# A 6 MB load split by batch between the copies of the alignment's choices

### Which function is being tuned?

```python
def _align_one(small, large):                  # small: context 1500x128, large: layernorm(x) 56x128
    D = _pairwise_euclidean(small, large)
    R = _dtw_cost(D)                           # r = d_ij + min(up, left, diag)
    i_idx, j_idx, valid = _backtrack(R, T_small, T_large)   # argmin(diag, up, left) at each step
    contrib = small[i_idx] * valid[:, None]
    return jnp.zeros((T_large, d)).at[j_idx].add(contrib)
...
x = x + tanh(g_xattn[0]) * align(ctx_1024, layernorm(x))
x = x + tanh(g_ffn[0]) * switch_ffn(layernorm(x))
x = x + tanh(g_xattn[1]) * cross_attention(layernorm(x), ctx_1024, mask)
x = x + tanh(g_ffn[1]) * grouped_moe(layernorm(x))
```

### What was edited?

The one load of `nat[0]` becomes eight, one for each batch of the half (750 KB each), issued after the copies of groups 0 to 7. The wait of TensorE for them counts eight transfers. The copies of the last group are written as four for SyncE and whatever is beyond four for ScalarE; the last group has four.

```diff
             sp.wait_ge(d_half, 2 * NU)
-            sp.dma_start(nat[0][0:KC], ctx.rearrange("b (p c) d -> p b c d", c=NC)[:, 0:8]).then_inc(in_nat, 16)
-            for t0, t1 in groups:
+            rows_of = ctx.rearrange("b (p c) d -> p b c d", c=NC)
+            for i, (t0, t1) in enumerate(groups[:-1]):
                 sp.wait_ge(v_u, t1 // 2)
                 for k, a, n, j in columns_of(t0, t1):
                     sp.dma_start(Vcol[k::NBLK, j:j + n, :],
                                  Rv[k::NBLK, a:a + n, 1:SW]).then_inc(v_put, 16)
+                if i < 8:
+                    sp.dma_start(nat[0][0:KC, i], rows_of[:, i]).then_inc(in_nat, 16)
+            sp.wait_ge(v_u, groups[-1][1] // 2)
+            for k, a, n, j in list(columns_of(*groups[-1]))[:4]:
+                sp.dma_start(Vcol[k::NBLK, j:j + n, :],
+                             Rv[k::NBLK, a:a + n, 1:SW]).then_inc(v_put, 16)
             sp.wait_ge(v_put, 16 * puts)
...
-            pe.wait_ge(in_nat, 16)
+            pe.wait_ge(in_nat, 128)
...
             for t in range(SLOTS, SLOTS + 3):
                 wave(t)
+            act.wait_ge(v_u, groups[-1][1] // 2)
+            for k, a, n, j in list(columns_of(*groups[-1]))[4:]:
+                act.dma_start(Vcol[k::NBLK, j:j + n, :],
+                              Rv[k::NBLK, a:a + n, 1:SW]).then_inc(v_put, 16)
             act.wait_ge(in_small, 16)
```

### What does the profiler show before the change?

How to read it: one execution, slowest core, us unless ns; L and a number is a source line. 1 busy time by engine, 2 the same in 40 slices (tenths; PEclk the granted TensorE clock), 3 DMA queues, 4 the chain that set the end, 5 groups by cost and what they waited for, 6 DMA issues and landing times.

```text
span 540.5 us, 7106 instructions
## 1 busy us (share of the span) xinstructions
PE 374.7 (69%) x2427; PEld 241.2 (45%) x2427; DVE 339.5 (63%) x979; ACT 212.0 (39%) x374; POOL 78.8 (15%) x88
## 2 busy tenths in 40 slices
PE   1599486688983060000697999986788757999996
PEld 0244233344440040000494676763576545577664
DVE  4643168799992288888665233948889064754553
ACT  2278265678874030000451433331378523222221
POOL 9000013244441000000000000000576200000000
PEclk9999796555555585555698599995699865999999
DMA  9969788633455533310005600000000000000001
GB/s 276 381 211 296 190 197 181 157 129 136 155 152 131 130 141 131 133 68 0 1 2 171 250 1 1 1 1 0 1 2 2 2 3 0 2 1 0 1 1 34
DMA packets 36024, 49.62 MB, mean 92 GB/s; under 512 B 4239, under 2 KB 33408, under 8 KB 35600
## 3 DMA queue, kind: packets, MB, share of 16 engines
q1 hardware_dynamic: 35984, 49.12, 30.3%
HBM read 37.94 MB, written 5.88 MB: 81 GB/s over the span
## 4 chain that ended last, share of the span: by engine, by line
PE 41%; DVE 31%; DMA 9%; ACT 7%; SPq 6%; issue 5%; POOL 1%; DVEq 0%; ACTq 0%; POOLq 0%
PE PS L606 10%; SPq L398 6%; PE PS L616 5%; DVE mrow L1060 4%; PE PS L578 4%; DMA dist<-CA 4%; PE PS L775 4%; DVE R L1040 4%; PE PS L777 4%; DVE mrow L1062 4%; PE PS L495 3%; DVE PS L1028 3%; PE PS L502 2%; PE PS L731 2%; DVE e L1066 2%
## 5 line engine op out<-in xcount | busy, mean ns | idle before, releaser
L1128 DVE SCALAR_TENSOR_TENSOR X<-PS,sm,X 128x128 f32<-128x128 f32 x128 | 36.0, 343 | 35.8 <-PE PS L606 35.6
L511 PEld LDWEIGHTS PS<-R,cst 128*128 128x128 f32 x138 | 33.3, 299 | 49.0 <-DVE R L1040 38.7
L436 POOL TENSOR_TENSOR diff<-R 128x188 f32<-128x188 f32 x70 | 35.0, 499 | 115.3 <-DVE PS L1033 114.6
L511 PE MATMUL PS<-R,cst 128*128 128x1 f32 x138 | 38.8, 350 | 15.0 <-DVE R L1040 8.3
L1040 DVE TENSOR_TENSOR_SCAN R<-PS,R 128x188 f32<-128x188 f32 x70 | 42.1, 602 | 5.3 <-ACT R L818 5.3
L564 PE MATMUL PS<-HS,cst 128*128 128x456 f32 x4 | 3.4, 1008 | 58.2 <-DVE HS L1072 58.2
L495 PE MATMUL PS<-CA,cst 128*64 128x376 f32 x128 | 29.4, 539 | 20.7 <-ACT CA L805 12.7
L447 POOL TENSOR_TENSOR CA<-CA,mrun 112x2000 f32<-112x2000 f32 x8 | 28.2, 3531 | 102.8 <-DVE mrun L1214 102.8
L1019 DVE TENSOR_SCALAR CA<-PS,st 128x376 f32<-128x376 f32 x32 | 19.3, 609 | 36.9 <-PE PS L502 24.7
L965 ACT ACTIVATE CA<-PS 128x448 f32<-128x448 f32 x32 | 17.4, 544 | 57.8 <-PE PS L777 54.6
L884 ACT ACTIVATE HS<-Eb,cst 128x896 f32<-128x896 f32 x12 | 12.4, 1042 | 63.2 <-DVE Eb L1077 62.2
(11 more groups left out here) (178 smaller groups left out, 773.6 us busy)
## 6 DMA issues: line engine op xcount, KB each, us to landing
VM<-in_ctxT SPq DMA_DIRECT2D x8, 752.0 KB, 10.3
CA<-in_ctx SPq DMA_DIRECT2D x1, 6000.0 KB
R<-in_ctx SPq DMA_DIRECT2D x1, 6000.0 KB
dist<-CA SPq DMA_DIRECT2D x32, 165.4 KB
R<-dist SPq DMA_DIRECT2D x7, 661.5 KB, 9.1
VM<-R SPq DMA_DIRECT2D x56, 82.2 KB, 2.2
CA<-in_ctxT SPq DMA_DIRECT2D x4, 752.0 KB, 11.5
VM<-in_ctxT SPq DMA_DIRECT2D x4, 744.0 KB, 8.1
```

The costliest lines, as they stand in the source:

```text
L436: pool.tensor_tensor(slot(diff[:, (t - 1) // 2 % 3], t - 1), Rv[:, t - 1, 1:SW], Rv[:, t - 1, 0:BR], ALU.subtract).then_inc(v_g, 1)
L511: pe.matmul(PS[:, 7, t:t + 1], C("shift"), Rv[:, t, BR:BR + 1], start=True, stop=True).then_inc(w_shift, 1)
L1128: ins = dve.scalar_tensor_tensor(X[:, 4 * th + t, :], PS[:, 6 + th, 128 * t:128 * t + 128], cf[:, 4 * th + t, e:e + 1], X[:, 4 * th + t, : ...
```

### What were the times without the change?

| | |
|---|---|
| time, median of 3 | 539.04 us |
| the profiled execution: own time, span | 542.36 us, 540.5 us |
| mean granted clock of TensorE | 0.771 |
| busy: PE, DVE, ACT, POOL | 374.7, 339.5, 212.0, 78.8 us |
| chain that ended last: PE, DVE, DMA, ACT, SyncE's queue | 41%, 31%, 9%, 7%, 6% |
| of it the copies' line, L398 | 6% |

### Faster or slower?

Run time went down by 1.0%.

| | before | after |
|---|---|---|
| time, median of 20 runs each | 539.86 us | 534.51 us (530.12 to 540.71) |
| ratio after to before, 95% interval | | 0.9897 [0.9876, 0.9917] |
| the profiled execution: own time, span | 542.36, 540.5 us | 532.62, 530.8 us |
| mean granted clock of TensorE | 0.771 | 0.773 |
| VectorE's wait for the copies, in the trace | 19.4 us | 12.0 us |

The kernel is faster by 1.0%, 5.3 us, where 11 us were forecast. The ratio leaves out executions more than 1.5% above the fastest of their kernel, three of the twenty after the change. The two traced executions lie 9.7 us apart. Of that 7.4 us are the wait; the wavefront ended 1.4 us earlier, and from the start of the walk to the end it is 0.9 us shorter.

The account below looks back on a forecast made before the run. The prediction took SyncE's queue, whose late copies hold up the walk back, as the bound. Starting the walk at 173.6 us, 11.5 us earlier, gave 539.0 - 11.5 = 527.5 us, stated as 528; range 525 to 537 us.

Parts of the forecast that it names:

- the path: SyncE's queue to walk back: the walk starts at the last landing, 185 us, and all that follows hangs on it.
- the floor: After VectorE's last step: choices about 3 us, four issues at 0.64 us, landing 2.2 us; walk back at 173.6 us.
- the landing of the last copies: Last group's copies on SyncE's queue: a landing of 2.2 us after the four issues.
- the stall: SyncE's queue behind the 6 MB load: 18 copies issued, then one issue stalls 35.2 us, ending near 150.7 us.
- the overlap: DMA engines: pieces use about a third of their time, copies about half, so most of a copy runs beside a piece.
- a partial backlog: Pieces and copies on SyncE's queue: a backlog would cost a few microseconds of the gain.
- The rival: SyncE's queue: pieces and copies do not overlap at all, 539 to 541 us; chances within 0.2% 0.09, slower 0.05.

### Why the forecast of 528 us was wrong, and what was right in it

**The main cause.** What delays the walk back is a 6 MB load over 125 partitions that keeps about five of the 16 DMA engines at work (31.6% of their time at 132 GB/s for a transfer of its shape alone, with five packets in flight), on the queue through which the copies of the choices also go. The change puts the load's pieces between the copies and so takes away one stall of 35.2 us, but the pieces still hold those few engines, and the last copies wait behind them: the last landing took 7.1 us in the change's first trace and 8.45 us in its second, against 2.17 us with the last two pieces issued behind the copies. VectorE's wait fell from 19.4 us only to 12.0 us (16.4 us in the second trace) instead of to 7.1 us. With each piece cut into 112 and 13 rows at the same places the wait is 7.1 us and the kernel takes 528.2 us; with nothing changed but the old single load cut so, 527.5 us, against 539.35 us before in the same session.

Each wait is from one trace of its kernel, the times are medians:

| kernel | wait of VectorE | time | before, same session |
|---|---|---|---|
| before | 19.4 us | 539.86 us | |
| all eight pieces ahead of the copies | 18.7 us | 539.39 us | 539.35 us |
| the change, two sessions | 12.0 and 16.4 us | 534.51 and 535.04 us | 539.86 and 539.64 us |
| last piece behind the copies | 8.9 us | 529.91 us | 539.64 us |
| last two pieces behind the copies | 7.1 us | 528.63 us | 539.35 us |
| pieces in place, cut by rows | 7.1 us | 528.2 us | 539.35 us |
| the one old load cut by rows | 7.1 us | 527.5 us | 539.35 us |

**Right: the path.** The forecast said that SyncE's late copies set the start of the walk back, and that all after it hangs on it. Where the wait fell by 12.3 us (19.4 to 7.1), the time fell by 10.7 to 11.9 us: nearly all of it reached the end.

**Right: the floor.** It reckoned 3 us for the last choices after VectorE's last step (measured 3.0), then four issues 0.64 us apart and one landing of 2.2 us, some 7.8 us of wait in all. The kernel with two pieces behind shows 7.1 us: that is the wait that the change would have reached with nothing of the load ahead of the last copies. (The sum counts the last issue twice, since a landing is timed from the start of its issue; three spacings come to 1.9 us, and the trace has 1.8.) The predicted 528 us is the time of that kernel (528.63).

**Wrong: the landing of the last copies.** The sum put it at 2.2 us, the median of the copies before the change, 51 of 69 of which were issued with the load through or all but through. In the change it was 7.1 and 8.45 us, so this term alone was 4.9 and 6.25 us too small. In the second trace SyncE also came to the last four copies 3.0 us late, a wait that the sum put at nothing. By the medians the change fell 6.2 us short (11.5 us forecast, 5.3 us measured).

**Misread: the stall.** The forecast had 18 copies issued behind the load and then one issue stalling until 150.7 us. The trace before shows the stall at the first copy (start us, us):

```profile
93.64 35.19 SPq L398 DMA_DIRECT2D VM<-R  x1
```

It ended at 128.8 us, and the next 17 copies were issued while the load still moved, up to 150 us, in 0.6 to 2.0 us each. The load's last row was through at 150.8 us by the packet records, so the 51 copies left at that time and the late walk back are as the forecast had them. But the misreading hid what a copy costs beside the load. The same trace gives it, for the copies of full size issued between 128 and 150 us (KB each, median us to landing):

```profile
VM<-R SPq DMA_DIRECT2D x11, 82.2 KB, 5.7
```

With 5.7 us in place of 2.2 us the sum would have come to 531 us.

**The step behind it: the overlap.** The forecast held that most of a copy can run beside a piece, since the pieces use about a third of the engines' time and the copies half. That share is an average over 16 engines; the third is five engines in full use, as the five packets in flight show. Copies alone have up to 18 packets in flight, so they use other engines too, and in the change's first trace, from 171 to 173.4 us, five or six packets were in flight for 95% of the time and fewer after that: what was left of the copies was on a few engines. That these are the load's five is an inference, since the trace does not name a packet's engine. An estimate from the rows of the trace before: a piece of 768 kB (750 KB as the profile counts, in units of 1024 bytes) at 132 GB/s takes 5.8 us of the five; the copies alone, between 152 and 182 us in the trace before, kept 56% of the engines' time busy, so eight copies 0.64 us apart take some 2.9 us of every engine; together 8.7 us in the 8.2 us between two groups. By this estimate there is no room left, and with only the last piece issued behind the copies it shows: the issue of a piece grows from 0.48 to over 2 us, and the wait is 8.9 us instead of 7.1 us. The forecast did name a partial backlog that would cost a few microseconds, and then put it at nothing in the sum.

**The rival** was that pieces and copies do not overlap at all, for 539 to 541 us. The change's 534.51 us is below that, so between the copies they overlap in part. Such a time came out only with all eight pieces in a row ahead of the copies (539.39 us).

**The size of the gain by traces and by times.** The first pair of traces shows 7.4 us less wait, the medians 5.3 us. The mean of the two traced waits of the change, 14.2 us, would give 5.2 us. Two traces, one of them of the longest execution of its session, are too few to call that shown; it stays open how the backlog is spread over the executions.

**Two engines for the last copies**: the last group has four copies and SyncE issues four, so ScalarE issues none, and this part of the change does nothing.

### What carries over to other kernels?

Read a DMA share well under 1 during a single large transfer as a question: are all engines a third busy, or a third of them full? If cutting the transfer by rows raises the share (here from 32% to 99% with 112 of 125 rows), it was the second. The last copies behind such a load landed in 7.1 and 8.45 us here, against 2.17 us with nothing of it ahead, however idle the average looked. Make such a load wide before reordering around it, and do not size the landing of a transfer by rows taken with nothing else in the queue if the change puts something ahead of it: look for rows of the same transfer beside the same load (here 5.7 us, in the trace before).

### What did the runs show of the hardware that was not expected?

- A load of 125 rows moved 132 GB/s with 31.6% of the engines' time and five packets in flight; cut into 112 and 13 rows it moved 227 GB/s with 99.3% (window of 10 us) and 16 in flight, each packet taking 0.436 us instead of 0.237 us.
- Issues of transfers stalled behind a load that was still moving: the first copy's issue took 35.2 us behind the single load, and eight pieces in a row took 30.5 us to issue, against 0.46 us for the first piece placed between the copies. Behind the load cut by rows the longest issue of a copy was 3.46 us. The stall cost only where something that was needed stood behind it: with the last two pieces behind the copies, the next load's issue took 14.15 us, and the kernel was 10.7 us faster than before.
- The wait behind a queue loaded to about its limit (by the estimate above) differed between executions: 12.0 and 16.4 us in two of the same kernel, at granted clocks of 0.773 and 0.775; it was 7.1 us in one trace of each of the three kernels that had no load left ahead of the last copies.
